# Row requests ahead of stores, group sums one batch later, and the last row block's tail over nine slots, in a two-layer graph network kernel

## The diff under test

Four things change. (1) In SyncE's queue `row_of` for the next segment comes ahead of the part stores, part loads, x1 loads and output stores that stood in front of it, and the output store of late segment f - 2 is issued in step f instead of that of f - 1. (2) For late segments `collect` on VectorE is placed behind the masks of the second batch after the segment's end instead of the first. (3) The tail of the last row block (S = 7) is taken apart: its `e_sums`, `high` and `low` are done in halves, and the steps move from offsets 2 to 5 to offsets 2 to 10 behind slot 64. (4) `h_sum` and what follows it come three slots later. No arithmetic is changed.

```diff
-            return [(S, k - 8 * (S + 1)) for S in range(NS) if 0 <= k - 8 * (S + 1) < 8]
+            return [(S, k - 8 * (S + 1)) for S in range(NS) if 0 <= k - 8 * (S + 1) < 11]
...
                 tail(S)
+                row_of(q)
+                next_rows(S)
                 for n in range(len(EARLY[S])):
-                    row_of(q)
-                    if n == 0:
-                        next_rows(S)
+                    if n + 1 < len(EARLY[S]):
+                        row_of(q + 1)
                     if q:
...
             tail(NS - 1)
+            row_of(LOWS + 1)
             part_store(LOWS - 1)
             for f in range(2 * NS):
+                if 1 <= f < 2 * NS - 1:
+                    row_of(LOWS + f + 1)
                 part_load(LOWS + f)
                 x1_load(f)
-                if f + 1 < 2 * NS:
-                    row_of(LOWS + f + 1)
-                if f:
-                    store(f - 1)
-            store(2 * NS - 1)
+                if f >= 2:
+                    store(f - 2)
+            for f in (2 * NS - 2, 2 * NS - 1):
+                store(f)
             all_stored(e)
...
-            def e_sums(S):
+            def e_sums(S, parts=(0, 1)):
                 sl = slice(JC * S, JC * (S + 1))
...
                 e.wait_ge(s_setc, 1)
-                for n, dst in enumerate((yT8, xg[:, :, :])):
-                    e.tensor_tensor(dst, X1[:, :, :], u_b[:, n, :].unsqueeze(1).broadcast_to([P, RB, D]),
-                                    ALU.mult).then_inc(s_pe, 1)
-                e.wait_ge(s_pe, 2 * S + 1)
-                e.reduce_sum(e1c[:, sl], yT8, AX).then_inc(s_e1c, 1)
-                e.wait_ge(s_pe, 2 * S + 2)
-                e.reduce_sum(t2[:, sl], xg[:, :, :], AX).then_inc(s_er, 1)
-                e.wait_ge(s_setc, 2)
-                e.wait_ge(s_e1c, 2 * S + 1)
-                e.tensor_scalar(e1c[:, sl], e1c[:, sl], c_sum[:, :], None, ALU.add).then_inc(s_e1c, 1)
-                e.wait_ge(s_er, S + 1)
-                e.tensor_scalar(t2c[:, sl], t2[:, sl], T2MAX, -T2MAX, ALU.min, ALU.max).then_inc(s_t2c, 1)
+                for n in parts:
+                    e.tensor_tensor((yT8, xg[:, :, :])[n], X1[:, :, :],
+                                    u_b[:, n, :].unsqueeze(1).broadcast_to([P, RB, D]), ALU.mult).then_inc(s_pe, 1)
+                if 0 in parts:
+                    e.wait_ge(s_pe, 2 * S + 1)
+                    e.reduce_sum(e1c[:, sl], yT8, AX).then_inc(s_e1c, 1)
+                if 1 in parts:
+                    e.wait_ge(s_pe, 2 * S + 2)
+                    e.reduce_sum(t2[:, sl], xg[:, :, :], AX).then_inc(s_er, 1)
+                if 0 in parts:
+                    e.wait_ge(s_setc, 2)
+                    e.wait_ge(s_e1c, 2 * S + 1)
+                    e.tensor_scalar(e1c[:, sl], e1c[:, sl], c_sum[:, :], None, ALU.add).then_inc(s_e1c, 1)
+                if 1 in parts:
+                    e.wait_ge(s_er, S + 1)
+                    e.tensor_scalar(t2c[:, sl], t2[:, sl], T2MAX, -T2MAX, ALU.min, ALU.max).then_inc(s_t2c, 1)
...
-            def low(S):
-
-                for k, f in ((0, bq), (2, dq)):
-                    hi, lo = table_place(S, k), table_place(S, k + 1)
+            def low(S, parts=(0, 2)):
+
+                for k in parts:
+                    hi, lo, f = table_place(S, k), table_place(S, k + 1), (bq, dq)[k // 2]
                     e.wait_ge(s_hi, 2 * S + k // 2 + 1)
...
                     ins = e.tensor_tensor(lo[:, :, D - 1], f[:, JC * S:JC * (S + 1)], hi[:, :, D - 1], ALU.subtract)
-                ins.then_inc(s_lo, 1)
+                if 2 in parts:
+                    ins.then_inc(s_lo, 1)
...
                 for q in ended(m - 1):
-                    collect(q)
+                    if q < LOWS:
+                        collect(q)
+                for q in ended(m - 2):
+                    if q >= LOWS:
+                        collect(q)
                 for q in ended(m - 4):
...
                         statistics(S)
-                    if off == 3:
+                    if off == 3 and S < NS - 1:
                         e_sums(S)
+                    if off == 3 and S == NS - 1:
+                        rs_of(S)
+                    if off in (4, 6) and S == NS - 1:
+                        e_sums(S, ((off - 4) // 2,))
                 if 1 <= k <= K:
...
                         x_and_bias(S)
-                    if off == 2:
+                    if off == 2 and S < NS - 1:
                         rs_of(S)
-                    if off == 4 + min(S, 1):
+                    if off == 4 + min(S, 1) and S < NS - 1:
                         low(S)
-                    if off == 5:
+                    if off in (8, 9) and S == NS - 1:
+                        low(S, (2 * (off - 8),))
+                    if off == (5 if S < NS - 1 else 10):
                         rows_sum(S)
...
                         exponents(q)
-                if k == K + 9:
+                if k == K + 12:
                     h_sum()
-                if k == K + 10:
+                if k == K + 13:
                     h_sum_copied()
...
-            def high(S):
+            def high(S, parts=(0, 2)):
...
                 e.wait_ge(s_bd, 2 * (S + 1))
-                for k, f in ((0, bq), (2, dq)):
-                    hi = table_place(S, k)
+                for k in parts:
+                    hi, f = table_place(S, k), (bq, dq)[k // 2]
                     for t in range(RB):
...
                 for S, off in tails(k):
-                    if off == 3:
+                    if off == 3 and S < NS - 1:
                         x1_of(S)
...
                 for S, off in tails(k):
-                    if off == 4:
+                    if off == (4 if S < NS - 1 else 6):
                         e1_turned(S)
+                    if off == (4 if S < NS - 1 else 7):
                         b_d_of(S)
...
                         y_of(S)
-                    if off == 4 and S:
+                    if off == 4 and 0 < S < NS - 1:
                         high(S)
+                    if off in (7, 8) and S == NS - 1:
+                        high(S, (2 * (off - 7),))
                 for m in at(k + 1):
...
                     after(m)
+                for S, off in tails(k):
+                    if off == 3 and S == NS - 1:
+                        x1_of(S)
             for m in range(NB, NB + AFTER):
...
                             o_of(S, 1)
-                    if off == 3:
+                    if off == (3 if S < NS - 1 else 5):
                         e1_turn(S)
...
                     weights()
-                if k == K + 8:
+                if k == K + 11:
                     h_sum()
-                if k == K + 9:
+                if k == K + 12:
                     h_sum_rows()
...
                 after(m)
```

## What the kernel has to compute

```python
# x: (8192, 128) f32, adj: (8192, 8192) int32
o1 = (adj == 1) @ (x @ w1)
o2 = (adj == 2) @ (x @ w2)
o3 = (adj == 3) @ (x @ w3)
x1 = layernorm(x + o1 + o2 + o3 + bias)

h  = x1 @ W.T + b
e  = (h @ we1 + be1) + (h @ we2 + be2).T
e  = where(e >= 0, e, 0.01 * e)
attention = softmax(where(adj > 0, e, -9e15), axis=1)
out = layernorm(x1 + attention @ h)
```

## The kernel as it stood

| | before |
|---|---|
| median of 3 runs | 1555.93 us |
| the profiled execution's own time | 1557.76 us |
| its span | 1556.1 us |
| TensorE (PE) busy | 1418.2 us, 91% |
| VectorE (DVE) busy | 1106.7 us, 71% |
| ScalarE (ACT) busy | 981.2 us, 63% |
| mean granted TensorE clock | 0.979 |

### Its profile

One profiled execution on the slowest core, in us unless ns is written; L12 is line 12 of the kernel. 1 busy time (PEld: TensorE's weight loads), 2 busy tenths in 40 slices (PEclk: granted clock), 3 DMA queues, 4 the chain that ended last, 5 costly groups with the idle time before them and its releaser, 6 DMA issues. The chain is left out here.

```text
span 1556.1 us, 19556 instructions
## 1 busy us (share of the span) xinstructions
PE 1418.2 (91%) x6934; PEld 669.7 (43%) x6934; DVE 1106.7 (71%) x2561; ACT 981.2 (63%) x1584; POOL 102.2 (7%) x137
## 2 busy tenths in 40 slices
PE   0887798979999999999999997999999999999996
PEld 0434343444444444444444443444444444444443
DVE  2667777877977967967967946577667676666663
ACT  1334527446457457457457558678888788788873
POOL 2111111100110110100101000000000000000000
PEclk9989899999999999999999998999999999999998
DMA  9999999994979779886889421000110000100100
GB/s 125 145 126 116 130 107 140 115 108 76 83 100 115 83 74 102 114 83 75 113 85 102 82 95 55 8 1 28 48 34 28 28 28 27 55 27 28 35 1 15
DMA packets 88980, 114.32 MB, mean 73 GB/s; under 512 B 5104, under 2 KB 71216, under 8 KB 88880
## 3 DMA queue, kind: packets, MB, share of 16 engines
q0 software_dynamic: 67584, 67.12, 47.1%
q1 hardware_dynamic: 21296, 45.92, 8.6%
HBM read 298.06 MB, written 16.29 MB: 202 GB/s over the span
## 5 line engine op out<-in xcount | busy, mean ns | idle before, releaser
L1234 PE MATMUL ps<-pos_masks,tables 128*128 128x512 fp8e4 x2048 | 613.6, 381 | 39.6 <-DVE pos_masks L616 39.6
L1023 ACT ACTIVATE neg_masks<-e_row,cols 128x512 int8<-128x512 f32 x816 | 509.8, 709 | 109.0 <-PE ps L1234 58.4
L1234 PE MATMUL ps<-neg_masks,tables 128*128 128x512 fp8e4 x1632 | 489.7, 382 | 0.0
L1187 PE MATMUL ps<-edge_masks,tables 128*128 128x512 fp8e4 (+1 forms) x2048 | 463.9, 385 | 0.0
L1234 PEld LDWEIGHTS ps<-pos_masks,tables 128*128 128x128 f16 x2048 | 199.6, 98 | 285.8 <-issue 57.0
L1187 PEld LDWEIGHTS ps<-edge_masks,tables 128*128 128x128 f16 x2048 | 201.6, 99 | 233.2 <-issue 13.3
L1234 PEld LDWEIGHTS ps<-neg_masks,tables 128*128 128x128 f16 x1632 | 160.6, 98 | 195.8 <-issue 5.5
L614 DVE TENSOR_TENSOR neg_masks<-pos_masks,neg_masks 128x2048 uint16<-128x2048 uint16 x102 | 125.0, 1225 | 92.6 <-ACT neg_masks L1023 89.9
L598 DVE TENSOR_SCALAR pos_masks<-edges 128x512 uint16<-128x512 uint16 x512 | 114.4, 286 | 89.4 <-PE ps L1234 89.4
L1002 ACT ACTIVATE packed_bf<-packed 128x1024 bf16<-128x1024 uint8 x64 | 72.3, 1130 | 149.4 <-DVE packed L588 149.4
L598 DVE TENSOR_SCALAR edge_masks<-edges 128x512 uint16<-128x512 uint16 x512 | 124.2, 308 | 54.4 <-PE ps L1187 53.4
(11 more groups left out here) (134 smaller groups left out, 850.5 us busy)
## 6 DMA issues: line engine op xcount, KB each, us to landing
adj_in<-adj POOLq DMA_DIRECT2D x84, 512.0 KB, 13.7
tables<-adj POOLq DMA_DIRECT2D x28, 512.0 KB, 32.3
e_row<-e_scratch SPq DMA_DIRECT2D x34, 256.0 KB, 3.9
edges<-adj POOLq DMA_DIRECT2D x16, 512.0 KB, 12.5
part_scratch<-a_c_rows SPq DMA_DIRECT2D x18, 256.0 KB, 4.1
part_in<-part_scratch SPq DMA_DIRECT2D x18, 256.0 KB, 3.1
edges<-x SPq DMA_DIRECT2D x8, 512.0 KB, 6.6
x_rows<-x SPq DMA_DIRECT2D x8, 512.0 KB, 7.2
```

The lines of the kernel that those rows point to most:

```text
L1023: ins = e.activation(gate_bufs[GATE[m]][:, n:n + GR].bitcast(I8), e1row[:, q % 2, :], ACT.Sign, bias=t2[:, JC * c + j:JC * c + j + 1])
L1187: ins = e.matmul(ps[:, h, :], v_hl[:, i, JC * c + j, :], U0[:, n:n + GR].bitcast(kind), start=c == 0 and j == 0 and i == 0, stop=c == NCH ...
L1234: ins = e.matmul(z_bank(q, k), tab[:, c, 2 * k + i, j, :], mask[:, n:n + GR].bitcast(F8A), start=first and j == 0 and i == 0, stop=final a ...
```

## Measured

New time over old: 0.9756, so faster.

The kernel after takes 1518.05 us (median of 4 runs, 1516.37 to 1520.15) against 1556.33 us before: a ratio of 0.9756, with a 95% interval from 0.9744 to 0.9767.

The account below looks back on a forecast made before the run. TensorE was taken to set the time, busy throughout in most stretches, so only its gaps could be won. Tail 11, late boundaries 11 and earlier row blocks 1 sum to 23 us: 1555.9 - 23 = 1533 us, range 1526 to 1543.

Parts of the forecast that it names:

- In the earlier row blocks the earlier row requests may save 1 us more: Early row blocks: asking for rows earlier may save 1 us beyond the tail and the late boundaries.
- The tail, 11 us forecast of 14 that were to be won: Last row block's tail: about 14 us of TensorE idle time and slow clock can be won, 11 us taken off.
- the clock at 3.7 us: Tail's second 20 us window: at granted clock 0.74, its 14.07 us busy hold about 3.7 us more than at full clock.
- 3 us left to ScalarE: Last row block's tail: ScalarE stays nearly full in these slots, so 3 us of the gain is left.
- The boundaries of late segments, 11 us forecast: Between late segments: earlier rows free the gates, later collect lets the next masks come first; 11 us off.
- the two windows from 1100 to 1500 us: Late segments: TensorE is idle for 2.55 and 9.92 us, 12.5 us in all.

## Looking back

### Why the prediction was wrong

**The main cause.** The kernel became 38.3 us faster (2.4%), where 23 were forecast, because TensorE, which sets the time, stood still at three kinds of places for work that other engines did in an unlucky program order, and all three are gone: 11.6 us in the early row blocks, 12.3 us in the last row block's tail and 14.7 us at the boundaries of late segments, read from the times at which the masks of each batch are made in the traces before and after. With the early part alone the kernel took 1544.8 us (12.2 us off), with the tail alone 1545.0 (12.0 off), with the late rows and the later collect 1542.7 (13.1 off). These sum to 37.3 of the 38.3 us.

**"In the earlier row blocks the earlier row requests may save 1 us more": wrong, and this is the step that failed.** They save about 12 us: with them alone 12.2 by the times, and 11.6 by the masks of the whole change. The term was put at 1 us with no row behind it. The trace of the kernel before had the place. Its SyncE queue (start us, us, engine, line, operation):

```profile
293.97 0.36 SPq L410 DMA_DIRECT2D e_row<-e_scratch  x1
318.06 0.32 SPq L416 DMA_DIRECT2D part_scratch<-a_c_rows  x1
318.42 0.43 SPq L425 DMA_DIRECT2D part_in<-part_scratch  x1
318.96 0.37 SPq L410 DMA_DIRECT2D e_row<-e_scratch  x1
```

And its ScalarE in the same stretch:

```profile
310.81 1.00 ACT L1011 ACTIVATE edges<-ps 128x1024 uint8<-128x1024 bf16 x1
326.25 5.00 ACT L1023 ACTIVATE neg_masks<-e_row,cols 128x512 int8<-128x512 f32 x8 [14.43 <-issue]
331.16 1.09 ACT L1002 ACTIVATE packed_bf<-packed 128x1024 bf16<-128x1024 uint8 x1
```

And TensorE, which waits for that conversion:

```profile
332.31 1.03 PE L1196 MATMUL ps<-idb,packed_bf 128*128 128x128 bf16 x8 [7.86 <-ACT packed_bf L1002]
```

The row issued at 318.96 had its own conditions met some 18 us earlier: the kernel after, which runs 1.4 us ahead here, issues it at 299.27. It stood in the queue behind a part store, which waited for a collect (done at 318.0) that VectorE issues only behind the masks of the next batch, and there was no batch in the slot between. ScalarE then stood 14.43 us in front of the gates, and behind them in its program stood the conversion (L1002) that TensorE needs to turn the next piece of the adjacency matrix. TensorE stopped for 7.86 us, and its granted clock was 0.50 from 332 to 335 us; the stop and the slow matmuls behind it are the 9.3 us that are won here. In the kernel after:

```profile
299.27 0.32 SPq L410 DMA_DIRECT2D e_row<-e_scratch  x1
316.69 0.32 SPq L416 DMA_DIRECT2D part_scratch<-a_c_rows  x1
```

```profile
309.46 1.00 ACT L1029 ACTIVATE edges<-ps 128x1024 uint8<-128x1024 bf16 x1
310.36 5.00 ACT L1041 ACTIVATE neg_masks<-e_row,cols 128x512 int8<-128x512 f32 x8
320.74 1.14 ACT L1020 ACTIVATE packed_bf<-packed 128x1024 bf16<-128x1024 uint8 x1 [5.38 <-DVE packed L591]
```

The row is asked for at 299.27, the gates run at 310.36 without a wait, and the conversion comes 10.4 us earlier. With this one request moved and nothing else, the kernel took 1547.8 us, 8.1 us off, and the masks behind it came 9.3 us earlier. The other 2.3 us of the early row blocks came with the other early requests, which weren't taken apart. The DMA share of this stretch (300 to 340 us) is 1.07 before and 1.08 after: full queues of loads ran beside the stall and were not its cause.

**The tail, 11 us forecast of 14 that were to be won: right in its cause, and nearly in its size.** Spread alone it gave 12.0 us by the times and 12.3 by the masks. Before, VectorE did this between two masks:

```profile
953.98 1.29 DVE L703 TENSOR_TENSOR a_c_rows<-ps,a_c_rows 128x512 f32<-128x512 f32 x2 [3.25 <-ACT a_c_rows L1077]
...
955.91 2.18 DVE L682 SCALAR_TENSOR_TENSOR tables<-x,cols,tables 128x127 f16<-128x127 f32 x8
...
958.09 2.17 DVE L682 SCALAR_TENSOR_TENSOR tables<-x,cols,tables 128x127 f16<-128x127 f32 x8
...
960.26 1.88 DVE L670 TENSOR_REDUCE h_part<-x 128x127 f32<-128x1016 f32 x1
...
962.38 0.89 DVE L598 TENSOR_SCALAR pos_masks<-edges 128x512 uint16<-128x512 uint16 x4
```

Both halves of the low tables and the sum over rows stood in one slot, 6.5 us ahead of masks that TensorE needed. Ahead of them VectorE had waited 3.25 us for an exponential of ScalarE (L1077), which stood behind both high tables (948.05 to 953.02 us). TensorE stood still for 8.0 us at once. Within this stop its granted clock fell to 0.50 (1.2 of 2.4 GHz), and it was 0.50 from 961 to 970 us, while the stop ended at 965.93. Spread over slots of 6.9 us each, pieces of 2.4 to 2.7 us fit into VectorE's and ScalarE's slack, and the clock stays at 1.00.

Of the 12.3 us, 9.9 are stops: with the tail alone spread, TensorE is idle for 2.6 us between 900 and 1000 us, against 12.5 before. The other 2.4 us are the clock: 12 matmuls took 5.05 us from 965.93 to 970.98 us where they take 2.6 at full clock. The prediction put the clock at 3.7 us; that was too much, as the 0.74 of its window also held some 5 us of the stop at half clock, which it had already counted as idle. Its 3 us left to ScalarE compare with the 2.6 us of stops that stay.

**The boundaries of late segments, 11 us forecast: the mechanism was right, the size too small.** They gave 14.7 us. I took only part of the 12.5 us of idle time that the two windows from 1100 to 1500 us showed. All of it went, and 2.2 us more, which the windows hide: a matmul is recorded with 380 ns, but TensorE starts one every 217 ns, so a stop reads some 0.16 us shorter than it is, and there were 14 stops (14 x 0.16 = 2.2; 12.5 + 2.2 = 14.7). With only the rows moved, the stop reads 0.81 us, while the period exceeds that without a stop by 29.49 - 28.52 = 0.97. The Trainium skill says in "Perfetto Trace Analysis", section "Tensor Engine Instruction (MATMUL, LD_WEIGHTS)", that the profiler computes the end of a matmul rather than observing it; the trace agrees.

**What the prediction did not see is that two chains held this boundary at once.** Through ScalarE: 25.1 us of its own work and then 5.3 to 5.5 us of store, loads and row in the queue, 30.4 us a period of four batches. Through VectorE: collect and the last segment's statistics ahead of the second masks, 7.7 us where TensorE has a batch of 6.9 to cover it, 29.5 us a period. TensorE's own need is 28.5. Before, the first two four-batch periods were 29.5 us, by VectorE's chain, and the five behind them 30.3 to 30.7, by ScalarE's. With the collect later alone, the first two fell to 28.5 us, the later ones stayed at about 30.4, and the kernel took 1554.4 us, 2.5 us off; with the rows earlier alone all these periods were 29.5 us and the kernel took 1549.4, 7.6 off; with both they were 28.52 us and it took 1542.7, 13.1 off. Over the late batches, by the masks: 1.6, 7.0 and 14.7 us.

Of ScalarE's 25.1 us, 2.56 are two loads of its function table (L1081 and L1085, 1.28 us each), since each segment needs an exponential and a square root. The Trainium skill, "ScalarE: Activation LUTs", section "What ACT_TABLE_LOAD costs", gives about 1283 ns for one; the trace agrees with 1.28 us.

**Nothing was given back.** From the kernel before to the one after, the distance won at batch 6 is still there at batch 45, that at batch 59 still at batch 84, and the last chain (collect, project, divide, statistics, scale, store) is as it was: the spans differ by 39.8 us where the last masks differ by 40.0. Only the kernel with one request moved lost 1.9 us again among the late batches, where TensorE's granted clock was 0.50 from 1419 to 1423 us.

### What to carry to other kernels

In a queue that is served in program order, a request stands behind every wait ahead of it: for each transfer that an engine waits for, compare the time at which its own conditions were met with the time at which it was issued, and put those with early conditions and near consumers first. Where work ends at the same place every period, sum up each engine's loop by itself: when two loops are both longer than the bottleneck's, as 30.4 and 29.5 us over 28.5 here, mending the shorter one alone shows little (2.5 us) and mending both shows more than the sum (13.1 us, where the other alone gave 7.6). A long idle time of an engine that is off the critical path, even with "issue" as its releaser, is to be looked up line by line before a stage is called bound by something else.

### What the runs showed of the hardware that I had not expected

- 256 KB rows of e1 need 3.6 to 4.0 us from issue to landing late in the kernel, but about 7.3 us at 319 us (issued at 318.96, gates at 326.25), where the adjacency matrix is loaded beside them at a DMA share of 1.07 and a part store and a part load were issued in the microsecond before. How much of it is each of the two wasn't tried.
- Full DMA engines did not bound the stretch that they filled: at the same share of 1.07 to 1.08 TensorE was busy for 32.04 of 40 us before and for 39.09 after.
- After a stop of TensorE its granted clock may be at the lower of its two levels, and this costs time beyond the stop. Around the 8.0 us stop of the kernel before it was 0.50 from 961 to 970 us, and around the 7.86 us stop 0.50 from 332 to 335 us. After two stops of 3.1 us each it went both ways: 1.00 in the kernel before (1430 to 1434 us), and 0.50 in the kernel with one request moved (1419 to 1423 us), whose next 14 matmuls started 0.42 us apart instead of 0.22.
